# A gated-attention and node-graph kernel: the order of clears, filler, folds and maskings in its opening

## The diff under test

GpSimd clears the tiles that block 1 reads first, issues its loads of scalars behind them, and clears `am` only once VectorE has scaled the first weights; the clears of `mst` and `mxp`, which block 2 reads, stand behind the copies of the heads. In the first two bodies VectorE masks scores 2 and 3 ahead of the states. The filler ahead of the gate projection is 3, 11 and 12 matmuls for f = 0, 1, 2 (it was 3 each), and that behind the output falls away for f = 2. The folds of nodes 4 and 5 and the biases go from the middle to the end of the second body.

```diff
--- before.py
+++ after.py
@@ -514,7 +514,7 @@
                 if old is not None:
                     sp.wait_ge(B["x_ps"], old.n * UNITS + UNITS)
                 else:
-                    sp.wait_ge(S["ones_ok"], 3)
+                    sp.wait_ge(S["ones_ok"], 5)
                 sp.wait_ge(B["mt_ok"], m.n + 1)
                 for b in range(BLOCKS):
                     sp.dma_start(mst[m.n % 2][0:(2 * MROW - 1) * MSTEP + 1:MSTEP, :, KT * VW * b:KT * VW * (b + 1)],
@@ -543,20 +543,17 @@
         @block.gpsimd
         def _(pool):
             pool.memset(ones[:, :], 1.0).then_inc(S["ones_ok"], 1)
-            for n in range(2):
-                pool.memset(mst[n][:, :, :], 0.0).then_inc(S["ones_ok"], 1)
-            for n in range(2):
-                pool.memset(mxp[n][:, :, :, MPARTS, :], 0.0).then_inc(S["pads_ok"], 1)
-            pool.dma_start(scal[:, 0:18], a["L0_ffn_ew"].rearrange("a b -> (a b)").partition_broadcast(P)).then_inc(L["scal_in"], 16)
-            pool.dma_start(scal[:, 18:24], a["L0_ffn_act_w"].partition_broadcast(P)).then_inc(L["scal_in"], 16)
-            pool.dma_start(lng[:, 0, :], a["L0_ffn_ln_g"].partition_broadcast(P)).then_inc(L["ln_in"], 16)
-            pool.dma_start(lng[:, 1, :], a["L0_ffn_ln_b"].partition_broadcast(P)).then_inc(L["ln_in"], 16)
-
             pool.memset(eps_col[:, :], RMS_EPS).then_inc(S["eps_ok"], 1)
             pool.memset(one_col[:, :], 1.0).then_inc(S["one_ok"], 1)
             pool.memset(qbd, 0.0).then_inc(S["pads_ok"], 1)
             pool.memset(keT, 0.0).then_inc(S["pads_ok"], 1)
             pool.memset(kvs, 0.0).then_inc(S["pads_ok"], 1)
+            pool.dma_start(scal[:, 0:18], a["L0_ffn_ew"].rearrange("a b -> (a b)").partition_broadcast(P)).then_inc(L["scal_in"], 16)
+            pool.dma_start(scal[:, 18:24], a["L0_ffn_act_w"].partition_broadcast(P)).then_inc(L["scal_in"], 16)
+            pool.dma_start(lng[:, 0, :], a["L0_ffn_ln_g"].partition_broadcast(P)).then_inc(L["ln_in"], 16)
+            pool.dma_start(lng[:, 1, :], a["L0_ffn_ln_b"].partition_broadcast(P)).then_inc(L["ln_in"], 16)
+
+            pool.wait_ge(S["wa_ok"], 1)
             pool.memset(am, 0.0).then_inc(S["am0"], 1)
             pool.wait_ge(L["const_in"], 16)
 
@@ -640,6 +637,9 @@
                     pool.tensor_tensor(w_res[:, c, :], we_raw[:, GRAPH[c]["e"][0], :], scal[:, 3 * c:3 * c + 1].to_broadcast([P, D]), ALU.mult)
                     n = pool.tensor_tensor(w_out[:, c, :], w_out[:, c, :], scal[:, 18 + c:19 + c].to_broadcast([P, D]), ALU.mult)
                 n.then_inc(S["scaled_ok"], 1)
+                for n in range(2):
+                    pool.memset(mst[n][:, :, :], 0.0).then_inc(S["ones_ok"], 1)
+                    pool.memset(mxp[n][:, :, :, MPARTS, :], 0.0).then_inc(S["ones_ok"], 1)
 
             def value_ones():
 
@@ -709,7 +709,7 @@
 
             def first(f, i, k, j):
                 if i is not None:
-                    act.wait_ge(S["pads_ok"], 5)
+                    act.wait_ge(S["pads_ok"], 3)
                     act.wait_ge(A["qke_ok"], i + 1)
                     for h in range(GH):
                         n = act.activation(qbd[QK:2 * QK, h, :], qe, ACT.Copy, scale=head_mask[:, h:h + 1])
@@ -950,10 +950,6 @@
                     if j is not None:
                         dve.wait_ge(A["res_ok"], j + 1)
                     dve.tensor_tensor(x2, quads(5), xn, ALU.add).then_inc(A["x2_ok"].sem, 1)
-                if isinstance(i, int) and i == 1:
-                    scale_fold(4)
-                    scale_fold(5)
-                    biases()
                 if e is not None:
                     newton(dve, ve3, rr3, rt3, e, "r3a", "r3b", "r3c", "rstd3_ok")
                 if f is not None:
@@ -1006,9 +1002,13 @@
                 if j is not None and not draining:
                     times_up(j, 0)
                     times_up(j, 1)
+                opening = isinstance(i, int) and i < 2
+                if opening:
+                    scores(i, 2)
+                    scores(i, 3)
                 if i is not None:
 
-                    dve.wait_ge(S["pads_ok"], 5)
+                    dve.wait_ge(S["pads_ok"], 3)
                     dve.wait_ge(A["kv_ps"], i + 1)
                     for c in range(3):
                         dve.scalar_tensor_tensor(kvs[0:QK, 0, c, :], update(0, c), ends(0, c), state_mask, ALU.mult, ALU.mult)
@@ -1026,7 +1026,7 @@
                 if i is not None:
                     dve.wait_ge(A["eg_ok"], i + 1)
                     dve.scalar_tensor_tensor(sg, sg, 1.0, bank[0][:, :], ALU.add, ALU.mult).then_inc(A["sg_ok"], 1)
-                if i is not None:
+                if i is not None and not opening:
                     scores(i, 2)
                     scores(i, 3)
                 if j is not None:
@@ -1048,6 +1048,10 @@
                     for c in range(2):
                         n = dve.scalar_tensor_tensor(gl[:, :, c * QK:(c + 1) * QK], zb, 0.0, za, ALU.min, ALU.subtract)
                     n.then_inc(A["gl_ok"].sem, 1)
+                if isinstance(i, int) and i == 1:
+                    scale_fold(4)
+                    scale_fold(5)
+                    biases()
 
             def moments(stats, mv, n, done):
 
@@ -1361,13 +1365,8 @@
                     gate(j, 1)
                 if isinstance(i, int) and i == 0:
                     warm(6)
-                if isinstance(i, int) and i == 1:
-                    fold_products(4)
-                    fold_products(5)
-                    for c in range(NODES):
-                        n = mm(bank[6][:, 64 + c:65 + c], wo_raw[:, c, :], bprod[:, c, 2:3])
-                    n.then_inc(S["bo_ps"].sem, 1)
-                    pe.wait_ge(S["fold_ok"], 5)
+                if isinstance(i, int) and i == 2:
+                    pe.wait_ge(S["fold_ok"], NODES)
                 if i is not None:
                     pe.wait_ge(A["qbd_ok"], i + 1)
                     pe.wait_ge(A["v_ok"], i + 1)
@@ -1381,7 +1380,6 @@
                     if isinstance(i, int) and i == 0:
                         warm(4)
                     if isinstance(i, int) and i == 1:
-                        pe.wait_ge(S["fold_ok"], NODES)
                         warm(4)
                 if e is not None:
                     transpose_x1(e, 2)
@@ -1426,7 +1424,7 @@
                         return
                 if f is not None:
                     if isinstance(f, int) and f in (0, 1, 2):
-                        warm(3)
+                        warm((3, 11, 12)[f])
                     pe.wait_ge(A["hT_ok"], f + 1)
                     if i is None:
                         pe.wait_ge(S["wz_ok"], 1)
@@ -1452,8 +1450,15 @@
                                        start=False, skip=True)
                     n.then_inc(A["o_ps"].sem, 1)
                 if f is not None:
-                    if isinstance(f, int) and f in (1, 2):
+                    if isinstance(f, int) and f == 1:
                         warm(3)
+                    if isinstance(i, int) and i == 1:
+                        pe.wait_ge(A["am_ok"], TPI * i + TPI)
+                        fold_products(4)
+                        fold_products(5)
+                        for c in range(NODES):
+                            n = mm(bank[6][:, 64 + c:65 + c], wo_raw[:, c, :], bprod[:, c, 2:3])
+                        n.then_inc(S["bo_ps"].sem, 1)
                     if i is None:
                         pe.wait_ge(S["wa_ok"], 1)
                     mm(bank[2][:, :], wa[:, 0:2 * QK], hT).then_inc(A["qkp_ps"], 1)
@@ -1715,7 +1721,7 @@
                     project_v(m, a)
 
             slots(pe, first, {0: fold_weights, 1: folded, 2: last_bias})
-            pe.wait_ge(S["ones_ok"], 3)
+            pe.wait_ge(S["ones_ok"], 5)
             node_slots(phase)
```

## What the kernel has to compute

```python
# block 1, on x = x + attn(layernorm(x)); 4 heads, chunks of 64 tokens
h = rms(x) * attn_norm_w
q, k, v = h @ Wq, h @ Wk, h @ Wv
b = cumsum(log_sigmoid(h @ Wgk1 @ Wgk2 + bgk2) / 16)       # within a chunk
A = where(tril, (q * exp(b) * scale) @ (k * exp(-b)).T, 0)  # the masking
o = A @ v + (q * exp(b)) @ S                                # S: the chunk states, carried on
o = rms(o) * silu(h @ Wg);  x2 = o @ Wo + x
y = x2 + silu(n @ W_gate) * (n @ W_up) @ W_down             # n = rms(x2)
# block 2, on x = x + ffn(layernorm(x)); a graph of 6 nodes, 8 heads
for c in range(6):
    q, k, v = (ew[c, i] * (nodes[src[i]] @ We[e[i]] + be[e[i]]) for i in range(3))
    nodes[c] = act_w[c] * mha(q, k, v, Wq[c], Wk[c], Wv[c], Wo[c]) + q
```

## Where the time went without the edit

| | before |
|---|---|
| median of 3 runs | 1020.2 us (1018.4 to 1020.35) |
| profiled execution's own time | 1018.69 us |
| its span | 1016.8 us |
| TensorE busy | 968.5 us (95%) |
| VectorE busy | 840.6 us (83%) |
| ScalarE busy | 691.8 us (68%) |
| GpSimd busy | 452.2 us (44%) |
| mean granted TensorE clock | 0.983 |

### Profiler output for the unedited kernel

How to read it: one execution, slowest core, us unless ns; L and a number is a source line. 1 busy time by engine, 2 the same in 40 slices (tenths; PEclk the granted TensorE clock), 3 DMA queues, 4 the chain that set the end, 5 groups by cost and what they waited for, 6 DMA issues and landing times.

```text
span 1016.8 us, 26341 instructions
## 1 busy us (share of the span) xinstructions
PE 968.5 (95%) x9513; PEld 684.0 (67%) x9513; DVE 840.6 (83%) x1879; ACT 691.8 (68%) x1520; POOL 452.2 (44%) x883
## 2 busy tenths in 40 slices
PE   7989999998799999999999999999999999999995
PEld 4765655555577777777777777677777777777763
DVE  5465777765689989988989899989898988998996
ACT  3345666665377777776776777777777677777775
POOL 4522222224334444444444358863443435534455
PEclk9889999999899999999999999999999999999998
DMA  9100000001344344344343444444434434344321
GB/s 233 41 1 0 2 0 0 0 1 44 123 137 160 127 153 144 128 160 137 129 166 131 141 156 143 143 138 140 158 127 152 146 131 166 128 147 150 128 97 33
DMA packets 109527, 112.86 MB, mean 111 GB/s; under 512 B 23355, under 2 KB 83519, under 8 KB 109407
## 3 DMA queue, kind: packets, MB, share of 16 engines
q1 hardware_dynamic: 108478, 111.09, 32.6%
q0 software_dynamic: 128, 0.14, 0.1%
q10 hardware_dynamic: 800, 0.05, 0.1%
HBM read 6.90 MB, written 2.10 MB: 9 GB/s over the span
## 4 chain that ended last, share of the span: by engine, by line
PE 74%; DVE 12%; POOL 5%; issue 4%; ACT 4%; DMA 0%; DVEq 0%; SPq 0%; POOLq 0%; ACTq 0%
PE bank L1317 73%; DVE region L1176 3%; DVE region L1108 1%; POOL hl L602 1%; POOL hl L599 1%; DVE region L998 1%; ACT region L845 1%; DVE region L1103 1%; ACT region L821 1%; POOL region L672 1%; DVE region L1096 1%; DVE region L963 1%; ACT region L715 1%; ACT L821 0%; DVE region L1089 0%
## 5 line engine op out<-in xcount | busy, mean ns | idle before, releaser
L1176 DVE TENSOR_REDUCE region<-bank 128x2 f32<-128x512 f32 x768 | 493.1, 675 | 64.9 <-PE bank L1317 54.3
L845 ACT ACTIVATE region<-bank 128x512 f32<-128x512 f32 x768 | 406.2, 599 | 177.3 <-PE bank L1317 166.5
L1317 PE MATMUL bank<-st 64*128 64x256 f32 x3072 | 311.4, 326 | 9.3 <-DVE region L1176 8.3
L1317 PEld LDWEIGHTS bank<-st 64*128 64x128 f32 x3072 | 245.5, 192 | 24.6 <-DVE region L1176 10.2
L1317 PE MATMUL bank<-region 128*32 128x256 f32 (+3 forms) x3554 | 250.0, 377 | 1.7 <-ACT region L845 0.7
L1317 PEld LDWEIGHTS bank<-region 128*32 128x32 f32 (+2 forms) x3554 | 130.6, 117 | 84.5 <-issue 15.8
L621 POOL TENSOR_TENSOR mxp<-region,one_col 128x16 bf16<-128x16 f32 x96 | 20.8, 217 | 344.8 <-DVE region L1176 344.8
L1317 PE MATMUL bank<-mst,ones 64*128 64x512 bf16 x768 | 152.5, 387 | 0.5 <-ACT region L845 0.2
L602 POOL TENSOR_TENSOR hl<-qk,hl 128x512 fp32r<-128x512 f32 x96 | 122.5, 1276 | 7.5
L599 POOL TENSOR_TENSOR hl<-qk,one_col 128x512 fp32r<-128x512 f32 x96 | 99.9, 1040 | 10.1 <-ACT qk L810 9.9
L1317 PEld LDWEIGHTS bank<-mst,ones 64*128 64x128 bf16 x768 | 37.9, 93 | 85.9 <-issue 38.6
(11 more groups left out here) (194 smaller groups left out, 1222.5 us busy)
## 6 DMA issues: line engine op xcount, KB each, us to landing
st<-hl SPq DMA_DIRECT2D x384, 256.0 KB, 2.6
mst<-mrows SPq DMA_DIRECT2D x384, 4.0 KB
out<-xall SPq DMA_DIRECT2D x14, 128.0 KB, 1.8
xall<-in_L_attn_hidden_states SPq DMA_DIRECT2D x1, 768.0 KB, 7.6
cst<-in_constants SPq DMA_DIRECT2D x1, 514.5 KB, 3.9
xT<-in_L_ffn_Wq SPq DMA_DIRECT2D x1, 384.0 KB
xT<-in_L_ffn_Wk SPq DMA_DIRECT2D x1, 384.0 KB
xT<-in_L_ffn_Wv SPq DMA_DIRECT2D x1, 384.0 KB
```

Of the source, the lines that this page charges most:

```text
L845: act.activation(to, x_bank(x, k, e)[:, :].rearrange("p (j q) -> p j q", j=2), ACT.Exp).then_inc(B["exp_ok"], 1)
L1176: dve.tensor_reduce(mx[s.n % 2][:, to:to + 2], s_bank(s, k, e)[:, :].rearrange("p (j k) -> p j k", j=2), AX_X, ALU.max, negate=True).then_ ...
L1317: return pe.matmul(o, w, x, start=start, stop=stop, skip_group_check=skip)
```

## Timing with the edit

Run time stayed within half a per cent, down by 0.32%.

The change makes the kernel 0.3% faster: the ratio to the kernel before is 0.9968 with a 95% interval of [0.9953, 0.9983]. The medians of 13 runs each are 1014.65 us (1010.73 to 1017.09) and 1019.14 us (1015.16 to 1020.35). The forecast was 7.8 us (0.8%); 3.3 us by the ratio, 4.5 us by the medians came.

What follows compares the result with a forecast made beforehand. TensorE binds the run, but in the opening, up to 82.5 us, it waits for VectorE and GpSimd chains. Gains of 1.7 + 1.8 + 4.3 = 7.8 us give 1012.4 us, 8 times in 10 within 1008.5 and 1017.5.

Steps and rivals of the forecast that it cites:

- The start: Opening: with GpSimd's clears over by about 4 us, ScalarE's root starts at 8.2 instead of 9.97 us, 1.7 us gained.
- The first body: First body: the last two maskings come 2 us earlier and TensorE's projection no longer waits for them, net 1.8 us.
- the 8 us at a clock of 0.57: First body: with the gap filled, the 8 us that ran at 0.57 run nearly at full clock.
- the states come 1.3 us later: First body: the states come 1.3 us later, and with them GpSimd's 5.03 us of head copies.
- The wait for GpSimd's copies of the heads: First body: TensorE now has to wait ahead of the folds for GpSimd's 5.03 us of head copies.
- the forecast's first two terms: Opening and first body: gains of 1.7 us at the start and net 1.8 us in the first body.
- The second body: Second body: folds off the path and a filled wait, against folds again and a state wait, net 4.3 us or more.
- folds and biases leave the path to the normalised rows: Second body: 2.7 us on TensorE and 2.7 us on VectorE leave this path, 3 us gained.
- the wait of 2.58 us is filled: Second body: the wait is filled and the 10 us at 0.51 run at full clock, 5 us gained.
- a new wait of 1 us for the states: Second body: counted against the gain, a wait of 1 us, beside 2.7 us for the folds.
- strongest way to slower: New copy and state waits pull the clock down, folds take 10 us more, about 1022 us; slower by over 0.2%: 0.05.
- The dip of the clock at the second body's start: Second body's start: the clock dip at 52 to 57 us was forecast to stay.

## Afterwards

### Why the prediction was wrong

The main cause of the measured outcome, a gain of 0.3% where 0.8% was forecast, is the new wait for the states. With the last two maskings ahead of them on VectorE the states come later, TensorE stands idle for 1.51 and 1.44 us behind the products with the masked scores, and its granted clock falls to one half (0.55 in the mean from 66 to 77 us of the second body, 0.72 from 32 to 38 us of the first). With seven filler matmuls put into these waits and nothing else changed, the clock stayed at 1.00, the stretch from the states' products to the end of the projections took 5.87 instead of 10.79 us, and the kernel took 1010.28 us (0.9921 of the kernel before, the changed one 0.9968): a gain of 0.8%, as large as the forecast. With the maskings put back behind the states it took 1008.67 us (0.9905). The new clears alone took 0.996, as large a gain as that of the whole change; in the profiled execution, which was 3.8 us ahead at the third body, 1.75 us of it came from the start and most of the rest from a clock that held at the second body's start. The filler alone took 0.9945, clears and filler together 0.9909, and 0.9905 with the folds moved too. So two parts bring time, the new order of maskings takes most of it away again, and the move of the folds shows no effect once the clock holds.

Step by step, in the two traces:

- The start, forecast at 1.7 us, since two small VectorE operations wait beside GpSimd's clears and ScalarE is free for the root only behind them: right in its mechanism. The two small VectorE operations fell from 4.97 and 4.90 us to 0.17 and 0.16 us, and ScalarE, which first copies the result of TensorE's first small transpose (7.06 to 7.33 us), became the next limit. The first transposes came 2.8 us earlier; 0.9 us of that is the load of the gate's bias landing earlier in this execution (the small transpose that waits for it starts at 6.75, not 7.61 us), as it did in the run with filler alone (6.79). 0.46 us were lost again, since a product of two SBUF tiles on VectorE ran beside GpSimd's at 12.7 us.
- The first body, forecast at 1.8 us more: 0.8 us came (the lead at the second body's start is 3.06 us, it was 2.3 us at the first body's start). That the wait of 2.29 us for the last masking goes was right. The claim that the 8 us at a clock of 0.57 would run nearly at full clock failed (0.72 from 32 to 38 us). That the states come 1.3 us later was right (1.4 us), but the wait that this makes was priced as a wait only. The wait for GpSimd's copies of the heads, which the forecast named, didn't show, as TensorE was late itself; once filler held the clock, it was 0.64 us, and the second body started 3.6 us earlier than before, where the forecast's first two terms make 3.5 us.
- The second body, forecast at 4.3 us: 0.35 us came. That folds and biases leave the path to the normalised rows was right (3.1 us, at the transposes, 6.19 less 3.06), and so was the filled wait (a lead of 7.0 us at the gate projection). The step that failed is the one that "the wait of 2.58 us is filled, and the 10 us at 0.51 run at full clock: 5 us". The forecast itself named a new wait of 1 us for the states just ahead of this stretch, and its sum took that wait as idle time only. It was 1.44 us, the clock fell, and the folds took 5.1 us instead of the 2.7 us set for them. The 4.9 us that the half clock costs there, by the run with filler in the waits for the states, more than cover the 4.4 us between the forecast of 7.8 us and the 3.4 us that the trace gained at the third body's start.
- The forecast's strongest way to slower, that the new waits pull the clock down ahead of the folds, was the right mechanism in the wrong place. It was put to the folds of nodes 0 to 3, where the clock had recovered by 38 us (1.00), and was taken as unlikely; for the folds of nodes 4 and 5 it happened.
- The dip of the clock at the second body's start stayed in the profiled execution (0.51 from 50 to 52 us, 0.64 from 52 to 54 us), as forecast. It is not fixed: with the clears alone, with the filler alone and with the folds put back the clock was 1.00 there in the profiled executions, behind the same wait of 0.96 us.

What stays open: in the kernel with the folds put back, the same wait of 1.44 us was followed by a clock of 1.00 in the profiled execution, and its executions fell into two groups, some 4 us apart, with mean clocks of 0.991 and 0.987 to 0.988. Of the changed kernel too the fastest execution, 1010.73 us, had a mean clock of 0.992, where the profiled one had 0.984. What decides in an execution whether the clock falls behind a wait of 1 to 1.5 us was not found. So the cause is shown for the profiled execution and for the median, and how often the wait brings the clock down is not known. The changed kernel's executions spread over 6.4 us (1010.73 to 1017.09 us), those with filler in the state waits over 0.3 us.

### What to carry to other kernels

When a wait is removed so that the clock holds, look for the next wait on TensorE in the same stretch, and price it twice: as idle time, and as the stretch behind it at half clock. A 1.44 us wait cost 4.9 us here, beside the wait itself. Look into the last wait ahead of the dense work for a place for filler, not only into the longest; and before two steps of VectorE are exchanged, see which of them has the longer chain behind it (the states have 3.2 us of GpSimd, the maskings have none).

### What the runs showed of the hardware

- The granted clock fell to 0.50 behind idle times as short as 0.96 us (at the start of the second body, 0.77 and 0.50 in the stretches from 52 to 54 and from 54 to 56 us of the kernel before, 0.51 from 50 to 52 us after the change), and held at 1.00 behind the same 0.96 us with the clears alone. It also held at 1.00 behind a longer one, of 2.00 us, at the start of the kernel before (12 to 16 us), where with the filler alone it was 0.57 behind 2.83 us. So in these traces the length of the wait alone doesn't say whether the clock falls. The Trainium skill, "TensorE: Matmul & The Clock Gate", Part 1: The HAM clock gate, says that the array's default is the throttled state and that activity releases it; the traces agree, in that the clock fell behind idle time, was back at 1.00 from 80 us after 11 us at 0.55 with TensorE at work (66 to 77 us of the changed kernel), and held at 1.00 from the second body's gate projection on in the four kernels in which matmuls whose results nobody reads filled nearly all idle time there.
- Two VectorE operations on 128 x 4 elements took 4.97 and 4.90 us beside GpSimd's clears, and 0.17 and 0.16 us without them. They began at 4.96 and 5.04 us and ended at 9.93 and 9.94 us, when the last of four clears in a row had ended (5.18 to 9.90 us), not behind the first of them: here the row of clears held them off as one block. The Trainium skill, "SBUF — State Buffer", section Who interferes with whom, says that VectorE and GpSimd share a pair of ports and that of two instructions that need it the second waits for the first to end; the 4.97 us, which end with the clears, agree with a wait for their end. By the same section a VectorE instruction with two inputs in SBUF contends with a GpSimd instruction that reads SBUF; the trace after the change agrees: L1043 has two and grew from 0.42 to 0.88 us beside L570, while L1041, with one input in PSUM, kept its 0.42 us.
